# One unit or two per GpSimd operation in a selective-scan and mixture-of-experts kernel

### What is the reference?

```python
x_dbl = xc @ W_xproj.T
dt = softplus(x_dbl[..., :RK] @ W_dt.T + b_dt)
Bm = x_dbl[..., RK:RK + NS]
Cm = x_dbl[..., RK + NS:]
a  = exp(dt[..., None] * A)
bx = dt[..., None] * Bm[:, :, None, :] * xc[..., None]   # the product the change is in
h  = a_t * h + b_t                                       # for every position t
y  = einsum('bdn,bn->bd', h, c_t) + xc * D_par
```

### What was edited?

The one GpSimd multiplication of 128 x 1024 elements per pair of units becomes two of 128 x 512, one behind the other; the semaphore is raised by the second. The B rows are read without a broadcast dimension. What is computed stays the same.

```diff
                     pool.wait_ge(*load_after(i, c, j, AHEAD))
-                    at = dd[:, j % SLOTS, :, 1, :]
-                    tt(at, at, bs[:, c % 2, :].unsqueeze(1).to_broadcast([P, 2, T]), ALU.mult).then_inc(sem["bx"], 1)
+                    for q in range(2):
+                        at = dd[:, j % SLOTS, q, 1, :]
+                        ins = tt(at, at, bs[:, c % 2, :], ALU.mult)
+                    ins.then_inc(sem["bx"], 1)
```

### Where does the old version spend its time?

The page is one execution under the profiler, slowest core; times in us unless marked ns, Lnnn a source line. Parts: engine busy times, 40 slices in busy tenths (PEclk is TensorE's granted clock), DMA queues, the critical chain, the costliest instruction groups (busy, mean ns, idle before and its releaser), DMA issues.

```text
span 7531.3 us, 62174 instructions
## 1 busy us (share of the span) xinstructions
PE 4919.1 (65%) x12674; PEld 1608.8 (21%) x12674; DVE 5610.7 (74%) x6068; ACT 4143.5 (55%) x7116; POOL 3285.8 (44%) x1636
## 2 busy tenths in 40 slices
PE   3566667666666666676666666666666667666668
PEld 0112222222222222222222222222222222222223
DVE  5777777777777777777777777777777777777783
ACT  4555555555555555565555655555555555555554
POOL 3444444444444444444444444444444444444441
PEclk6688888888888888888888888878888888888889
DMA  5766666666666665666666666666666666666662
GB/s 160 180 160 161 154 170 157 168 156 159 161 162 170 153 160 148 168 169 159 153 155 166 171 162 155 159 168 158 172 160 159 158 166 168 162 156 161 164 170 56
DMA packets 202075, 1200.06 MB, mean 159 GB/s; under 512 B 36273, under 2 KB 37329, under 8 KB 70377
## 3 DMA queue, kind: packets, MB, share of 16 engines
q1 hardware_dynamic: 201704, 1196.90, 62.5%
HBM read 1112.87 MB, written 83.89 MB: 159 GB/s over the span
## 4 chain that ended last, share of the span: by engine, by line
DVE 27%; PE 21%; DMA 18%; issue 16%; ACT 10%; POOL 6%; DVEq 2%; SPq 1%; ACTq 0%; POOLq 0%
DMA dd<-spill 16%; PE ga L393 14%; DVE pa L835 12%; DVE hy L804 4%; POOL dd L986 3%; PE gd L413 2%; PE py L385 2%; POOL za L1006 2%; ACT ge L640 1%; DVE xn_s L904 1%; DVE za L864 1%; ACT ge L643 1%; DVE hc L841 1%; POOL v L1009 1%; SPq L336 1%
## 5 line engine op out<-in xcount | busy, mean ns | idle before, releaser
L986 POOL TENSOR_TENSOR dd<-dd,bs 128x1024 f32<-128x1024 f32 x1024 | 2464.3, 2407 | 3271.5 <-DMA dd<-spill 3270.2
L835 DVE TENSOR_TENSOR_SCAN pa<-pa,state,dd 128x512 f32<-128x512 f32 x2048 | 2584.2, 1277 | 190.1 <-ACT pa L609 166.3
L609 ACT ACTIVATE pa<-dd,small_s 128x512 f32<-128x512 f32 x2048 | 1385.1, 684 | 331.4 <-DMA dd<-spill 286.3
L604 ACT ACTIVATE state<-pa 128x2 f32 (+1 forms) x1024 | 175.2, 171 | 2053.5 <-DVE hy L804 1987.5
L804 DVE TENSOR_TENSOR hy<-pa,cs 128x1024 f32<-128x1024 f32 x1024 | 1247.7, 1218 | 33.2
L413 PE MATMUL gd<-hc,w_s 128*128 128x512 f32 x2048 | 1136.1, 681 | 184.8 <-DVE hc L841 184.5
L393 PE MATMUL ga<-tn_s,w_s 128*128 128x512 f32 x2048 | 1012.4, 630 | 72.4 <-ACT hc L593 48.9
L385 PE MATMUL py<-hy,red_s 128*32 128x512 f32 x4096 | 643.3, 705 | 155.6 <-DVE hy L804 155.6
L413 PEld LDWEIGHTS gd<-hc,w_s 128*128 128x128 f32 x2048 | 428.0, 219 | 856.0 <-issue 608.5
L393 PE MATMUL ga<-sq,mean_s 128*128 128x512 f32 x384 | 270.8, 827 | 462.7 <-ACT sq L637 307.5
L922 DVE SCALAR_TENSOR_TENSOR yg_s<-xcs,small_s,py 128x512 f32<-128x512 f32 x128 | 95.7, 748 | 613.4 <-PE py L385 612.7
(11 more groups left out here) (136 smaller groups left out, 6495.2 us busy)
## 6 DMA issues: line engine op xcount, KB each, us to landing
dd<-spill SPq DMA_DIRECT2D x1024, 768.0 KB, 6.1
dd<-spill SPq DMA_DIRECT2D x1024, 256.0 KB, 7.0
spill<-v SPq DMA_DIRECT2D x128, 512.0 KB
xn_s<-in_x SPq DMA_DIRECT2D x32, 512.0 KB, 11.7
x_s<-in_x SPq DMA_DIRECT2D x32, 512.0 KB, 10.9
out_y<-fin_s SPq DMA_DIRECT2D x64, 256.0 KB, 4.1
w_s<-in_w SPq DMA_DIRECT2D x2, 2048.0 KB
wf_s<-in_wf SPq DMA_DIRECT2D x1, 256.0 KB
```

The lines of the kernel that those rows point to most:

```text
L604: f(to, pa[:, 2 * j % 4:2 * j % 4 + 2, T - 1], ACT.Copy).then_inc(sem["saved"], 1)
L609: f(pa[:, u % 4, :], dd[:, u // 2 % SLOTS, u % 2, 0, :], ACT.Exp, scale=col("A", group(u)[2])).then_inc(sem["exp"], 1)
L835: nc.vector.tensor_tensor_scan(pa[:, u % 4, :], pa[:, u % 4, :], dd[:, u // 2 % SLOTS, u % 2, 1, :], state_at(i % PER_IMAGE, n), ALU.mult, ...
L986: tt(at, at, bs[:, c % 2, :].unsqueeze(1).to_broadcast([P, 2, T]), ALU.mult).then_inc(sem["bx"], 1)
```

### How long did it take before?

| what | value |
|---|---|
| median of 3 runs | 7528.69 us |
| the profiled execution's own time | 7532.91 us |
| span of that execution | 7531.3 us |
| VectorE busy | 5610.7 us (74%) |
| TensorE matmul busy | 4919.1 us (65%) |
| ScalarE busy | 4143.5 us (55%) |
| GpSimd busy | 3285.8 us (44%) |
| mean granted TensorE clock | 0.826 |

### What happened to the run time?

New time over old: 0.9952, so close to no change.

The kernel with the product in halves takes 7492.82 us, the median of 4 runs (7487.64 to 7493.29), against 7525.57 us for the kernel before in 4 runs. The ratio is 0.9952, with a 95% interval of 0.9935 to 0.9969: 33 us faster.

The account below looks back on a forecast made before the run. The prediction held that no one engine bounds the kernel, with VectorE busiest at 74%. It summed 7529 + 30 (longer waits) - 60 (shorter holds) = 7499 us and predicted 7500 us, range 7450 to 7560.

Parts of the forecast that it names:

- No one engine bounds the kernel, and the scan hardly waits for the product: Whole kernel: VectorE is busiest at 74%, and its scan waits once for GpSimd's product, for 15.4 us.
- Added work of 0.2 us per pair, 205 us in all, nearly all in idle time: GpSimd products: two halves take about 2534 ns against 2332 ns whole, over 1024 pairs; GpSimd idles 3271.5 us before them.
- 20 us more of waiting in the softplus step, and 10 us allowed for others: Preparation steps behind products in GpSimd's order: VectorE's 98 waits for L1006 grow 0.2 us each; 30 us added in sum.
- An operation on SBUF is held until GpSimd's current instruction ends, so halves bound the hold to about 1.27 us: VectorE lines L904, L864, L852: durations exceed the least by at most about one GpSimd product; halves admit them sooner.
- Halving the products' share of the held time gives 150 us of VectorE time, of which 40%, 60 us, reaches the end: VectorE holds: roughly 400 us excess, three quarters of GpSimd's busy time being products; halving that share takes 60 us off.
- the uniform 40%: Share of the 150 us of saved VectorE time counted as reaching the end, since VectorE also idles for other engines.
- A gain spread over all holds: The 60 us gain was reckoned from the summed excess of L852, L864, L904 and smaller lines, roughly 400 us.
- The way to a slower kernel, held by both halves in turn while GpSimd's longer queue delays each chunk: Each of 128 chunks delayed 0.3 to 0.4 us, about 7570 us; chance of slower by over 0.2%: 0.23.

### Why the prediction came out right, and where its steps were off

The main cause of the 33 us is a collision in one place. VectorE operations on SBUF alone are held until GpSimd's current instruction ends. A tile is 512 positions and has four chunks; 26 tiles from the middle of the run were compared. In 10 of them, before the change, the two mean subtractions in the second chunk (chunk 1), 0.68 us each, were held twice in turn and took 4.5 us, and the gate product behind them (L887), 1.23 us when free, was held for 1.6 to 2.1 us more. Those tiles lasted 233.66 us against 229.59 us for the other 16. With the product in halves no tile is of the long kind. A double hold is left in 7 tiles, 1.1 us shorter, and they average 231.26 us; the other 19 take 229.55 us, as before. The average tile goes from 231.16 to 230.01 us, and 1.15 us over 32 tiles is 37 of the 45 us between the two profiled spans.

The experiment that shows it: only those two subtractions read one operand from PSUM, so that they cannot be held, after a wait for VectorE's own last scan, and subtract something other than the mean. With whole products this kernel took 7451.22 us, against 7519.16 us for the kernel before on the same chip, and with halves 7449.0 us. Of the halves' gain nothing is left in the total. In chunk 1 alone halves still save 0.83 us per tile in this kernel, and the other chunks lose as much, so the other holds are not shown to be free of cost.

- **No one engine bounds the kernel, and the scan hardly waits for the product.** Right. The scan waited for GpSimd 15.4 us before and 18.9 us after.
- **Added work of 0.2 us per pair, 205 us in all, nearly all in idle time.** Right: GpSimd is busy 189.8 us more and idles 138 us less before its products.
- **20 us more of waiting in the softplus step, and 10 us allowed for others.** The first measured 17.1 us. The other 10 us has no row of its own; VectorE's time outside its instructions grew by 13.3 us in all.
- **An operation on SBUF is held until GpSimd's current instruction ends, so halves bound the hold to about 1.27 us.** Right, and the core of the case: the greatest hold went from 2.21 to 1.13 us.
- **Halving the products' share of the held time gives 150 us of VectorE time, of which 40%, 60 us, reaches the end.** This is the step that missed. Held time fell from 459 to 398 us, by 61 us, so the term was 2.5 times too large. The share of the products was read well: 353 of the 459 us end behind them, about three quarters, and the other 106 us stayed. It is the halving that failed: the 353 us became 292 us, not 177. A run of held operations is held by each half in turn: in the router steps at the end of chunk 1 the 32 holds behind one product became 63 behind its halves, and the sum stayed (68.3 and 68.4 us). And operations that had run free are now caught for a short time: the softplus step L864 was held 57 times before and 71 times after. The number came out near because the uniform 40% was also wrong, in the other direction: what VectorE saved was mostly in chunk 1, in the tiles where a hold set the tile's time. Two wrong factors, one too large and one too small, gave about the right product, and that was luck.
- **A gain spread over all holds.** The sum took it so, and it is not. With halves in only 4 of the 32 products of a tile the ratio to the kernel before was 0.9932, and with halves in only the other 28 it was 0.9938, although held time fell in the second by only 18 us. Either set removes all or nearly all the long tiles (none and 2 of 26), the first by shorter holds, the second by moving the start of a product to the other side of one VectorE operation.
- **The way to a slower kernel, held by both halves in turn while GpSimd's longer queue delays each chunk.** With halves both parts occur and are outweighed. With more pieces the longer queue wins. With four pieces of 128x256 the kernel took 1.0016 times the kernel before (1.0005 to 1.0027): VectorE was busy 95.7 us less and the span less its busy time grew by 114.2 us, 76.1 us of it in the wait for the softplus step.

What stays open: on another chip, a split of every product into 128x992 and 128x32 leaves the long instruction and 11 long tiles of 26, and the kernel still took 0.9968 times the kernel before (0.9952 to 0.9985). Its ordinary tiles were 0.7 us shorter than those of the one profile of before; a cause was not isolated. So a part of what a split brings can come from moved timing alone: on that chip the uneven split took 26 us less than the kernel before, and halves in only 4 of the 32 products took another 27 us less. How many long tiles the kernel before has in a run other than the profiled one was not seen either. Its 20 runs on that chip spread from 7506 to 7559 us, and the 6 with halves in 4 products, which has no long tile, only from 7482 to 7496 us. That would fit a changing number of long tiles, and is not shown.

### What carries over to other kernels?

Compare the least and the greatest duration of each VectorE line that works on SBUF alone: where the excess is as long as a GpSimd instruction, it is a hold, and no wait in the profile tells of it. Do not price such holds by their sum; look for the tiles or rounds that last longer than the others and for the hold that sets them, since there one operand in PSUM, or another order, is worth more (68 us here, in a kernel that subtracts something other than the mean) than shorter GpSimd instructions everywhere (33 us). The time that a hold costs includes what it sets off: here a second operation, L887, was held only in the tiles with the first collision. Split GpSimd's work once, not finely: each further instruction has its fixed price and delays what stands behind it. Four pieces took 7552.86 us here, against 7544.52 us for whole products on the same chip.

### What did the runs show of the hardware?

- A GpSimd multiplication of 128x32 took 378 ns on average, 128x256 777 ns, 128x512 1318 ns and 128x1024 2407 ns, holds by VectorE included. The least durations were 240, 712, 1252 and 2332 ns. By the two in the middle, an estimate: about 0.17 us of each is there whatever the length.
- The hold works both ways: adding up in the same manner, GpSimd's own instructions were held for about 105 us in all before and 150 us after, and VectorE's operations of one SBUF and one PSUM operand (L835, L804, L812, L880) never.
- About 0.2 us in the order of start of one VectorE operation and one GpSimd instruction made 4 us in the tile: the operation that ran free led to the longer tile, and the one that was held for 2.1 us to the shorter. The Trainium skill, in "SBUF — State Buffer", section "Who interferes with whom", says that the order of issue decides which of the two is blocked; the traces agree, with L864 at 0.41 us when it starts 0.15 us ahead of the product and 2.54 us when it starts 0.09 us behind. By the records of the kernel before, L864 still ran free each of the 6 times it started up to 0.04 us behind a product, and was held each time from 0.05 us on.
